# Two maxima matmuls on the two 64-row halves of the TensorE array, in a gated cross-attention kernel

### What is the reference?

```python
q = query @ Wq + bq
kv = context @ Wkv + bkv                      # 128 -> 256
k, v, q = split into 16 heads of 8 features
scores = jnp.einsum('bhid,bhjd->bhij', q, k) * scale
scores = jnp.where(mask[:, None, None, :], -jnp.inf, scores)
attn = jax.nn.softmax(scores, axis=-1)
out = jnp.einsum('bhij,bhjd->bhid', attn, v)
return out.transpose(0, 2, 1, 3).reshape(b, sq, d) @ Wout + bout
```

### Which lines change?

The contraction of the maxima matmul is laid out in two halves of the 128 rows. Rows 0 to 63 hold the three terms of the features of heads 0 and 1 of a group, rows 64 to 112 those of heads 2 and 3, with a mask row in each. A pair of heads then needs one half alone, so that two matmuls (64 and 49 rows) are issued one after the other on different rows and to different banks. Queries for the maxima are expanded to two heads (112 columns) instead of four. Key rows leave the projection in another order (wk1p), so that each stack row is read from DRAM as 8 KB in one piece. Weights and biases of the queries are laid out to match by copies on GpSimd and by small loads; VectorE corrects the rest rows of the queries in two pieces where it had one, for the later half of the tokens only after the first sample's maxima.

```diff
@@ stack
-kstack = [sb(f"kstack{s}", [P, HG, SKP], F32R, ...)]
+kstack = [sb(f"kstack{s}", [P, KC, HG, 512], F32R, ...)]
-qm = [sb(f"qm{s}", [P, HG, GH, SQ], F32R) ...]
+qm = [sb(f"qm{s}", [P, HG, 2, SQ], F32R) ...]
-mask_row of 1 partition; for part, src in enumerate((0, 0, 1)):
-    sp.dma_start(raw(kstack[s][part * GROWS:(part + 1) * GROWS, :, cols]),
-                 k12_rows[bass.ds(b, 1), :, src, cols].rearrange("o (g r) n -> r (o g) n", r=GROWS))
+mask_row of 2 partitions; for row, src, first, n in ((48, 0, 0, 2 * PART), (0, 0, 0, PART), (16, 1, 0, PART), (80, 0, PART, PART), (96, 1, PART, PART)):
+    sp.dma_start(raw(kstack[s][row:row + n, c, :, :].rearrange("r g n -> r (g n)")),
+                 k12_rows[bass.ds(b, 1), c, src, first * HG:(first + n) * HG, :].rearrange("o (r g) n -> (o r) (g n)", g=HG))
@@ TensorE
-pe.matmul(psum, wk1[:, :], ctxT[s][:, c * 512:(c + 1) * 512], ...)
+pe.matmul(psum, wk1p[:, :], ctxT[s][:, c * 512:(c + 1) * 512], ...)
-                psum = MB[m % 3]
                 if first is None:
-                    pe.wait_ge(m1_kept, b * NM + (m - 2))
+                    pe.wait_ge(m1_kept, b * NM + (m - 1))
-                q = qm[s][0:MAX_ROW, pair // 2, 2 * (pair % 2):2 * (pair % 2) + 2, :]
-                pe.matmul(psum[0:PQ, :], q, kstack[s][0:MAX_ROW, pair // 2, c * 512:(c + 1) * 512],
-                          start=True, stop=True).then_inc(m1_done, 1)
+                for p, part in enumerate((slice(0, HALF), slice(HALF, MAX_ROW))):
+                    pe.matmul(MB[(m + p) % 3][0:PQ, :], qm[s][part, pair // 2, :, :], kstack[s][part, c, pair // 2, :],
+                              start=True, stop=True).then_inc(m1_done, 1)
@@ order of a step: k = 0 and 2 now stand for two maxima each
                     next_scores(t0 + 3, 1 - slot)
-                    next_maxima(u, (1,))
+                    next_maxima(u, (2,))
                     values1(s, t0)
                     values1(s, t0 + 1)
-                    next_maxima(u, (2,))
                     ...
-                    next_maxima(u, (3,))
@@ GpSimd, at the start
+            pool.wait_ge(small_loaded, SMALL)
+            nc.gpsimd.tensor_copy(wk1p[...], wk1[...]).then_inc(turned_weights, 1)
+            ... three more copies into wq1p
@@ GpSimd, ahead of the loop
-                nc.gpsimd.memset(kstack[s][MASK_ROW:P, :, :].bitcast(F32), 1.0)
+                nc.gpsimd.memset(kstack[s][ONES:HALF, :, :, :].bitcast(F32), 0.0)
+                nc.gpsimd.memset(kstack[s][96:P, :, :, :].bitcast(F32), 1.0)
@@ VectorE
-            for m in range(2 * HG): one rest piece of 32 rows
+            for m in range(HG): keep_rest(m)   # two rest pieces each
             for m in range(NM):
                 keep_max(0, m)
             turn_max(0)
+            for m in range(HG, 2 * HG):
+                keep_rest(m)
```

More of the change, by code:

```diff
@@ L71 @@
 MASK_ROW = 3 * GROWS
-MAX_ROW = MASK_ROW + 1
+HALF = P // 2
+PART = GROWS // 2
+ONES = 2 * PART
+OTHER = HALF + 3 * PART
+MAX_ROW = OTHER + 1
+ONE_TERM = ((0, 0), (16, 0), (48, 0), (64, PART), (80, PART), (96, PART))
+SMALL = 208
 QCOLS = GH * SQ
@@ L133, in build @@
         wq1 = sb("wq1", [P, HG, MASK_ROW])
+        wq1p = sb("wq1p", [P, HG, OTHER])
         wk1 = sb("wk1", [P, D])
+        wk1p = sb("wk1p", [P, D])
         wv1 = sb("wv1", [P, D])
@@ L141, in build @@
         bcol = sb("bcol", [P, 2])
-        bq1 = sb("bq1", [MASK_ROW, HG])
-        own_head = sb("own_head", [MASK_ROW, GH])
-        q96 = sb("q96", [MASK_ROW, HG, TOK], F32R)
+        bkey = sb("bkey", [P, 2])
+        bq1 = sb("bq1", [OTHER, 2, HG])
+        own_head = sb("own_head", [OTHER, GH])
+        own_pair = sb("own_pair", [OTHER, 2])
+        q112 = sb("q112", [OTHER, HG, TOK], F32R)
         qs = [sb(f"qs{s}", [P, HG, GH, SQ], F32R) for s in range(SLOTS)]
-        qm = [sb(f"qm{s}", [P, HG, GH, SQ], F32R) for s in range(SLOTS)]
+        qm = [sb(f"qm{s}", [P, HG, 2, SQ], F32R) for s in range(SLOTS)]
         order_0 = sb("order_0", [P, NT, E0])
@@ L208, in build @@
         two = ExitStack()
-        kstack = [sb(f"kstack{s}", [P, HG, SKP], F32R, scope=two) for s in range(SLOTS)]
+        kstack = [sb(f"kstack{s}", [P, KC, HG, 512], F32R, scope=two) for s in range(SLOTS)]
         k12 = sb("k12", [P, 2, SKP], F32R, scope=two)
@@ L247, in build @@
         small_loaded = sem("small_loaded")
+        turned_weights, stack_cleared, stack_loaded, own_pair_done = sem("turned_weights"), sem("stack_cleared"), sem("stack_loaded"), sem("own_pair_done")
         ffn0_loaded = sem("ffn0_loaded")
@@ L305, in build @@
         NM = PAIRS * KC
-        KDMA = 4
+        KDMA = 6
         MIXB = (PS[4], PS[5], PS[6], PS[7], PS[2], PS[3])
@@ L321, in build @@
         mask_rows = nc.dram_tensor("mask_rows", (B, SKP), F32).ap()
-        k12_rows = nc.dram_tensor("k12_rows", (B, P, 2, SKP), F32).ap()
+        k12_rows = nc.dram_tensor("k12_rows", (B, KC, 2, P, 512), F32).ap()
         MB = (PS[1], PS[2], PS[0])
@@ L350, in _ @@
             for name, t in (("pick", pick_f[:, :]), ("rows", rows[:, :]),
-                            ("gates", gates[:, :]), ("wq1", wq1[:, :, :]), ("bq1", bq1[:, :]), ("own_head", own_head[:, :]), ("wk1", wk1[:, :]), ("wv1", wv1[:, :]),
+                            ("gates", gates[:, :]), ("wq1", wq1[:, :, :]), ("wk1", wk1[:, :]), ("wv1", wv1[:, :]),
                             ("wo1", wo1[:, :]), ("bcol", bcol[:, :]), ("pick_out", pick_out[:, :, :, :])):
                 sp.dma_start(t, a[name]).then_inc(small_loaded, 16)
+            for g in range(HG):
+                sp.dma_start(bkey[g:P:HG, :], a["bcol"][g * GROWS:(g + 1) * GROWS, :]).then_inc(small_loaded, 16)
             for r in range(4):
@@ L361, in _ @@
                 sp.dma_start(t, a[name]).then_inc(ffn0_loaded, 16)
+            sp.wait_ge(stack_cleared, 3)
+            for row, feature in ONE_TERM:
+                sp.dma_start(bq1[row:row + PART, :, :], a["bq1"][feature:feature + PART, :].unsqueeze(1).to_broadcast([PART, 2, HG])).then_inc(stack_loaded, 16)
+                sp.dma_start(own_head[row:row + PART, :], a["own_head"][feature:feature + PART, :]).then_inc(stack_loaded, 16)
             def next_keys(s, b):
@@ L386, in stack_keys @@
                 cols = slice(c * 512, (c + 1) * 512)
-                sp.dma_start(raw(kstack[s][MASK_ROW:MASK_ROW + 1, :, cols]),
-                             mask_rows[bass.ds(b, 1), cols].unsqueeze(1).to_broadcast([1, HG, 512])).then_inc(kst_loaded[s][c], 16)
+                sp.dma_start(raw(kstack[s][ONES:OTHER + 1:OTHER - ONES, c, :, :]),
+                             mask_rows[bass.ds(b, 1), cols].unsqueeze(1).to_broadcast([2, HG, 512])).then_inc(kst_loaded[s][c], 16)
                 sp.wait_ge(k12_stored[c], (b + 1) * 16)
-                for part, src in enumerate((0, 0, 1)):
-                    sp.dma_start(raw(kstack[s][part * GROWS:(part + 1) * GROWS, :, cols]),
-                                 k12_rows[bass.ds(b, 1), :, src, cols].rearrange("o (g r) n -> r (o g) n", r=GROWS)).then_inc(kst_loaded[s][c], 16)
+                for row, src, first, n in ((48, 0, 0, 2 * PART), (0, 0, 0, PART), (16, 1, 0, PART), (80, 0, PART, PART), (96, 1, PART, PART)):
+                    sp.dma_start(raw(kstack[s][row:row + n, c, :, :].rearrange("r g n -> r (g n)")),
+                                 k12_rows[bass.ds(b, 1), c, src, first * HG:(first + n) * HG, :].rearrange("o (r g) n -> (o r) (g n)", g=HG)).then_inc(kst_loaded[s][c], 16)
             def load_max(b, s):
@@ L404, in _ @@
             for s in range(SLOTS):
-                sp.wait_ge(kones_done, s + 1)
+                sp.wait_ge(kones_done, 2 * s + 2)
                 for c in range(KC):
@@ L455, in _ @@
             for s in range(SLOTS):
[L456 to L461, removed]
+                nc.gpsimd.memset(qs[s][96:P, :, :, :].bitcast(F32), 0.0).then_inc(pool_done, 1)
+                pool.wait_ge(pool_done, 2 * s + 1)
+                nc.gpsimd.memset(qm[s][96:P, :, :, :].bitcast(F32), 1.0).then_inc(pool_done, 1)
+            pool.wait_ge(pool_done, 2 * SLOTS)
+            nc.gpsimd.memset(bq1[ONES:HALF, 0, :], 0.0).then_inc(stack_cleared, 1)
+            pool.wait_ge(stack_cleared, 1)
+            nc.gpsimd.memset(bq1[ONES:HALF, 1, :], 1.0).then_inc(stack_cleared, 1)
+            pool.wait_ge(stack_cleared, 2)
+            nc.gpsimd.memset(own_head[ONES:HALF, :], 1.0).then_inc(stack_cleared, 1)
+            pool.wait_ge(stack_cleared, 3)
+            nc.gpsimd.memset(wq1p[:, :, ONES:HALF], 0.0).then_inc(pool_done, 1)
+            pool.wait_ge(pool_done, 2 * SLOTS + 1)
             nc.gpsimd.iota(order_0[:, :, :], [[0, NT], [-1, E0]], base=E0, channel_multiplier=0,
@@ L465, in _ @@
                            allow_small_or_imprecise_dtypes=True).then_inc(order_done, 1)
+            pool.wait_ge(small_loaded, SMALL)
```

(94 more changed lines are left out.)

2 lines of the change are left out of this document (1 added, 1 removed).

### What does the profiler show before the change?

The page is one execution under the profiler, slowest core; times in us unless marked ns, Lnnn a source line. Parts: engine busy times, 40 slices in busy tenths (PEclk is TensorE's granted clock), DMA queues, the critical chain, the costliest instruction groups (busy, mean ns, idle before and its releaser), DMA issues.

```text
span 776.9 us, 16695 instructions
## 1 busy us (share of the span) xinstructions
PE 712.2 (92%) x6193; PEld 523.5 (67%) x6193; DVE 453.5 (58%) x948; ACT 343.0 (44%) x515; POOL 240.9 (31%) x209
## 2 busy tenths in 40 slices
PE   4979999699799779999999999999999999998895
PEld 3458988698566534777777777777777777555342
DVE  3365665202445669566666666666676667223876
ACT  2324554210135330555665556555565555341242
POOL 3122321000501120445555455554555550000122
PEclk9998999679589975999999999999999999995798
DMA  9626888400019701477676776767767663200000
GB/s 231 209 96 214 284 257 243 114 2 1 0 34 263 207 0 42 124 208 198 172 206 190 213 192 171 207 188 213 199 166 210 198 169 69 85 1 0 1 0 24
DMA packets 40154, 108.86 MB, mean 140 GB/s; under 512 B 6525, under 2 KB 8106, under 8 KB 40122
## 3 DMA queue, kind: packets, MB, share of 16 engines
q1 hardware_dynamic: 33210, 83.25, 40.3%
q0 software_dynamic: 6912, 25.17, 8.6%
HBM read 82.62 MB, written 25.72 MB: 139 GB/s over the span
## 4 chain that ended last, share of the span: by engine, by line
PE 82%; DVE 8%; DMA 6%; ACT 2%; issue 1%; SPq 1%
PE bank L793 13%; PE bank L813 13%; PE wide L806 12%; PE wide L631 7%; PE wide L732 6%; PE wide L728 5%; PE bank L673 4%; PE wide L935 3%; DMA ctxn<-in_ctxn 3%; PE bank L617 3%; PE bank L800 2%; DVE mx L1364 2%; PE bank L604 2%; PE wide L708 2%; PE bank L700 2%; PE bank L693 2%
## 5 line engine op out<-in xcount | busy, mean ns | idle before, releaser
L1364 DVE TENSOR_REDUCE mx<-bank 112x1 f32<-112x512 f32 x384 | 252.7, 686 | 103.9 <-PE bank L793 100.3
L1078 ACT ACTIVATE p<-wide 128x896 f32<-128x896 f32 x192 | 165.8, 915 | 65.0 <-PE wide L806 62.6
L793 PE MATMUL bank<-kstack,qm 97*112 97x512 f32 x384 | 171.1, 496 | 2.7 <-DVE q L1358 1.4
L806 PEld LDWEIGHTS wide<-qs,kstack 128*128 128x128 f32 x768 | 105.9, 193 | 18.1 <-ACT p L1078 3.8
L806 PE MATMUL wide<-qs,kstack 128*128 128x224 f32 x768 | 111.2, 284 | 2.0 <-ACT p L1078 2.0
L813 PE MATMUL bank<-p,V 128*32 128x168 f32 (+1 forms) x2304 | 110.9, 298 | 0.5 <-ACT p L1078 0.3
L813 PEld LDWEIGHTS bank<-p,V 128*32 128x32 f32 x2304 | 78.9, 110 | 32.3 <-issue 21.7
L793 PEld LDWEIGHTS bank<-kstack,qm 97*112 97x112 f32 x384 | 67.0, 183 | 49.7 <-issue 33.5
L515 POOL TENSOR_TENSOR k<-kf,zero 128x512 fp32r<-128x512 f32 x40 | 41.4, 1036 | 156.0 <-ACT kf L1084 156.0
L631 PE MATMUL wide<-p0T,ctxn 108*128 108x64 f32 x448 | 62.9, 307 | 7.6 <-DMA ctxn<-in_ctxn 6.5
L631 PEld LDWEIGHTS wide<-p0T,ctxn 108*128 108x128 f32 x448 | 60.6, 220 | 11.1 <-issue 7.7
(11 more groups left out here) (173 smaller groups left out, 809.1 us busy)
## 6 DMA issues: line engine op xcount, KB each, us to landing
kstack<-k_rows SPq DMA_DIRECT2D x144, 256.0 KB
ctxT<-in_ctxT SPq DMA_DIRECT2D x32, 768.0 KB, 6.0
k_rows<-k POOLq DMA_DIRECT2D x48, 512.0 KB, 3.2
ctxn<-in_ctxn SPq DMA_DIRECT2D x16, 756.0 KB
w<-in_w SPq DMA_DIRECT2D x3, 512.0 KB
f<-in_f SPq DMA_DIRECT2D x2, 768.0 KB
kstack<-mask_rows SPq DMA_DIRECT2D x48, 8.0 KB
qs<-negmT SPq DMA_DIRECT2D x48, 1.0 KB
```

What stands on the lines that cost most here:

```text
L793: pe.matmul(psum[0:PQ, :], q, kstack[s][0:MAX_ROW, pair // 2, c * 512:(c + 1) * 512], start=True, stop=True).then_inc(m1_done, 1)
L806: mm = pe.matmul(wide[slot][:, g // 2, (g % 2) * QCOLS:(g % 2 + 1) * QCOLS], kstack[s][:, g, t * P:(t + 1) * P], qs[s][:, g, :, :], start= ...
L1078: nc.scalar.activation(p1[t % 4][:, :, :], wide[slot][:, :, 0:2 * QCOLS], ACT.Exp, scale=SCALE1).then_inc(exp1_done, 1)
L1364: nc.vector.tensor_reduce(mx3[:, pair, c:c + 1], MB[m % 3][0:PQ, :], AX, ALU.max).then_inc(m1_kept, 1)
```

### What were the times without the change?

| what | value |
|---|---|
| median time | 770.76 us (765.74 to 777.24, 3 runs) |
| profiled execution | 778.59 us, span 776.9 us |
| TensorE matmul busy | 712.2 us, 92% of the span |
| VectorE busy | 453.5 us, 58% |
| ScalarE busy | 343.0 us, 44% |
| GpSimd busy | 240.9 us, 31% |
| DMA | 108.86 MB, mean 140 GB/s |
| chain that ended last, by engine | PE 82%, DVE 8%, DMA 6%, ACT 2% |
| chain, by line (largest) | L793 13%, L813 13%, L806 12%, L631 7%, L732 6%, L728 5% |

### What was expected?

The prediction took TensorE to bound the second attention's loop. From 770.8 us it took 40 for the halved columns, added 3 for extra pieces, copies and loads and 8 for height changes: 742 us; it predicted 741, range 727 to 764.

### Did it help?

The edit cost 2.4% of the run time.

The changed kernel takes 790.33 us (median of 4 runs, 786.89 to 792.08) against 773.67 us before (median of 4 runs, 765.74 to 777.24; the forecast started from 770.76, the median of the first three). The ratio is 1.0245 with a 95% interval of 1.0146 to 1.0344. So the changed kernel is slower, clear of the noise, but the interval doesn't settle whether by more than 2%.

A forecast was written before the change was run, and what follows sets the result against it.

The forecast's parts named there:

- 40 less 8: In the loop: 87 steps saving 0.46 us each give 40 us; changes of height give 8 us back.
- The bound: In the second attention's loop: TensorE bounds it, a step about 4.0 us; VectorE, 2.4 us a step, doesn't take over.
- The overlap of the halves: Maxima in the loop: two array halves work at once, so a pair costs about 0.23 us; a step loses 0.46 us.
- the price of a change: In each loop step: four changes between full and half height, up to 0.07 us each, up to 24 us; a third expected.
- the 0.19 us above: Maximum behind the value matmuls: 0.42 us against 0.23; the 0.19 more is for leaving those, which the projection will pay instead.
- The way to the other side: Wide halves don't overlap, or height changes drain the array: 0.1 to 0.3 us more a step, 780 to 797; slower: 0.06.
- The costs ahead of the loop: Second pieces of the query rests and the later copies and loads: an estimated 3 us added.
- the maxima ahead of the loop: The 36 maxima ahead of the loop go at VectorE's pace already and gain nothing.

### Why was the prediction wrong?

The forecast was 741 us (727 to 764), faster; measured are 790.33 us, slower than 773.67 us before (ratio 1.0245, 1.0146 to 1.0344).

**The main cause.** A step of the loop saves 0.46 us of columns and pays 0.50 us for changing the shape of the array. (The shape is the part of it that a matmul takes: all 128 rows, one half of 64 rows, or a column tile of 32 columns, as the matmuls by the values do.) The step had two changes (into and out of the column tiles of the values) and has five. A single visit to half height, added to the kernel before as a matmul of 8 columns, made the loop 26.4 us longer over 96 visits than the same matmul at full height: 0.275 us a visit, 0.14 us a change. Three more changes are 0.41 us by that measure, and 0.50 us by the step itself (0.46 us saved, 0.04 us lost). Running the changed kernel's maxima at full height, one after the other, left the loop 3.6 us shorter (378.5 against 382.1 us). So the loop, forecast 32 us shorter (40 less 8), became 2.3 us longer, and costs ahead of the loop, some 16 us, were left uncovered. Whether the price is the array running empty, or weights that are no longer loaded ahead, is not separated.

**The bound.** That TensorE holds the loop was right: the chain of waits after shows only matmuls there.

**The overlap of the halves** was right. It had been inferred from products on 64 rows that followed each other every 0.055 us. Issuing each pair twice added 0.24 us for two more matmuls of 512 columns, the price of one.

**The step that failed** was the price of a change: "At up to 0.07 us a change, an estimate from a third of the 0.19 us above, ... I expect a third", which gave 8 us back. That is 0.023 us a change for four changes a step, with no reason for either third. Measured are 0.14 us a change with the extra matmul and 0.17 us by the step itself, for three changes more: 36 to 44 us in 87 steps, all of the 40 us. The 0.19 us that a maximum paid for coming behind the values was a nearer guide, taken whole. The prediction was right that the projection would pay it instead: its two matmuls of 512 columns take 1.05 us behind the values, where they took 0.86. The way to the other side that the prediction named (780 to 797 us: each change of height drains the array) covers what was measured, but not by its own sum. The halves do overlap, so that a pair's columns cost 0.23 us and not 0.46, and the changes eat that; and the loop is only 2.3 us longer, so most of the loss comes from ahead of it. That 790 us lies in this range is in part luck.

**The costs ahead of the loop** were put at 3 us and measured at some 16. Three terms were missed. GpSimd clears two strips of the stack where it cleared one, and VectorE's three operations of the second layer norm end only when both are done: 9.02 us in place of 4.25. The second pieces of the query corrections were seen and sized too low: all eight pieces of the later half of the tokens now stand between the maxima of the first and the second sample, 5.66 us in which VectorE takes no maxima. And the prediction said that the maxima ahead of the loop "go at VectorE's pace already and gain nothing"; they lose. Two at a time over three banks, the next pair waits for the first reduction of the last one, and VectorE then waits for the pair: 1.55 us for two reductions against 1.20. Only 0.06 us of this is there at the full clock (1.26 us); the rest came with the lower clock (0.50), which the old order had too and bore without loss. With the memsets put behind the normalization and half of the correction pieces left out, the kernel took 775.56 us, 14.8 us less and 0.5% above the kernel before (interval 0.0 to 1.0%).

**The sum again**, from measured terms on the 773.67 us of before: +6.0 to the experts, +0.5 in them, +10.8 in the maxima ahead of the loop, +2.3 in the loop, is 793 us; 790.33 was measured. The terms come from one pair of traces, and about 1.1 us of the first is not the change's.

### What carries over to other kernels?

Half-height matmuls at the same time halve the columns, but each change between full height, half height and column tiles costs about 0.14 us in this kernel, as much as some 300 columns (512 take 0.23 us). This was measured on a single visit to half height a step and fits the sum of three changes more in a step; the column tiles were not measured by themselves. Count the changes in a step of the loop, and use the halves only where several pairs can stand in a row: here the first pair of a step saved 0.23 us and cost two changes, about 0.28 us. No run here shows a long row of pairs, but a second pair right behind the first cost only its columns. And where two results come at once, look whether the reader still gets its work without a gap, and what else a new layout has to clear or correct on the engines ahead of the loop.

### What did the runs show of the hardware?

- A change of the array's shape has a price even for a matmul of 8 columns: 0.275 us for going to 64 rows and back. At 128 rows the same matmul added 384.6 - 379.8 = 4.8 us to the loop over 96 of them, 0.05 us each.
- Both maxima of a pair, 64 and 49 rows, run at once: a second pair right behind the first added 0.24 us, which is what a single full-height matmul of 512 columns takes (0.23).
- VectorE's normalization of 3 x 128 columns (0.86 us alone) took 4.25 us beside one GpSimd memset of 5.2 us and 9.02 us beside two, and 0.86 us once the memsets came later. The Trainium skill describes this in SBUF — State Buffer, section SBUF: two separate sides: the two engines share a pair of ports, which VectorE takes when it runs in a mode of two ports or has two inputs in SBUF (the latter only against a GpSimd operation that reads SBUF), and whichever starts first holds it for the whole instruction while the other is blocked. In which mode the three operations ran, no trace shows. The trace agrees in that VectorE's last operation ended at 196.32 us, 0.09 us after the second memset (196.23).
- The granted clock falls to 0.50, its lower level of 1.2 GHz, in the maxima ahead of the loop, where TensorE waits for VectorE; there a pair takes 0.77 us in place of 0.49 us, which lengthens the round from pair to reduction from 1.26 to 1.55 us. Before, the same stage had the same clock (0.50 from 300 to 310 us) and its reductions still followed each other every 0.60 us, as VectorE had a bank in hand. The pairs after, at the full clock and at the lower one:

```profile
285.75 0.49 PE L832 MATMUL bank<-kstack,qm 64*112 64x512 f32 x2 [0.76 <-DVE mx L1408]
287.01 0.49 PE L832 MATMUL bank<-kstack,qm 64*112 64x512 f32 x2 [0.77 <-DVE mx L1408]
299.23 0.77 PE L832 MATMUL bank<-kstack,qm 64*112 64x512 f32 x2 [0.78 <-DVE mx L1408]
300.78 0.77 PE L832 MATMUL bank<-kstack,qm 64*112 64x512 f32 x2 [0.78 <-DVE mx L1408]
```
